# Twelve-stage decoder on 8 cores: one routine for self- and cross-attentions of width 8, other first loads, layer norm in halves

## The diff under test

- `self_attention` and the width-8 use of `cross_attention` become one `narrow_attention` with the kinds rope, prior and cross. The cross kind has 4 stacks of 4 heads; its keys of one head are padded from 77 to 78 columns.
- The stack matrix (the 0/1 pattern that spreads a head over its 32 rows) is no longer loaded with the weights (2048 columns). A pattern of 512 columns is part of the constants, and ScalarE makes the four stacks' matrices from it with four copies, each scaled by a 0/1 column.
- The queries for the transposed scores are the kept stack times a float32r identity (before: two products with the spread matrices), and the row maxima are turned in float32r (before: minima in float32).
- Signs: the scores are no longer negated, minima become maxima, and the factor 8**-0.5 moves into the exponential.
- In the kinds prior and cross the rounded part is taken straight from PSUM with the bias in the same operation.
- In cross the keys' part is made before the layer norm's transposes, GpSimd makes the four masked copies of the keys of each stack, and the order of TensorE's work is interleaved by stack.
- Layer norm: the variance and power operations work on two row tiles at once; the power waits for all x tiles at the end. `WARM`, the number of products that TensorE does in an opening while it waits for x, goes from 2 to 1 in every stage that uses the default.
- First loads: X and the constants first and alone waited for; then the first stage's weights in another order of columns; rows, context and indices are loaded while stage 0 runs.

```diff
-WARM = 2
+WARM = 1
@@ Norm
-            t = step - 2
-            if 0 <= t:
-                dve.wait_ge(chain.sem, joined[t])
-                dve.tensor_scalar(core.ln_var[:, t:t + 1], core.ln_mv[:, t, 1:2], 1e-5, None, ALU.add).then_inc(self.var_ready, 1)
+        for half in self.halves:
+            for t in range(half.start, half.stop):
+                dve.wait_ge(chain.sem, summed[t])
+                chain.done(dve.bn_aggr(core.ln_mv[:, t, :], core.ln_stats[:, t, :]))
+            chain.wait()
+            dve.tensor_scalar(core.ln_var[:, half], core.ln_mv[:, half, 1], 1e-5, None, ALU.add).then_inc(self.var_ready, 1)
...
+                pool.tensor_tensor(rstd[:, half], var[:, half], core.const("minus_half")[:, half], ALU.pow).then_inc(self.rstd_ready, 1)
+        pool.wait_ge(self.xn_ready, self.nt)
@@ narrow_attention, GpSimd
+                if cross:
+                    pool.wait_ge(ku_kept, 1)
+                    for j in range(NSTACK):
+                        for g in range(STACK):
+                            pool.tensor_scalar(KS[:, j, g, :], KU[:, j, :], stack_of[:, g:g + 1], shift_row[:, g:g + 1],
+                                               ALU.mult, ALU.add).then_inc(k_headed, 1)
@@ TensorE
+                if cross:
+                    st.arrive(pe)
+                    pe.matmul(ps_s[:, 1, 0:SCE], st.piece("wk"), core.ctxT[:], start=True, stop=True).then_inc(k_made, 1)
+                    values()
+                    norm.tensor(pe, ps_m, ps_p[:, 3, :])
+                    pe.wait_ge(spread_kept, NSTACK)
+                    pe.wait_ge(k_low, 1)
+                    for j in range(NSTACK):
+                        stack_product(pe, ps_p[:, j, 0:SCE], j, 1, high_k, low_k).then_inc(k_stacked, 1)
+                    pe.wait_ge(norm.xnT_ready, 1)
+                    pe.matmul(ps_s[:, 0, 0:NQ], st.piece("wq"), norm.xnT[:], start=True, stop=True).then_inc(q_made, 1)
+                    pe.wait_ge(ku_kept, 1)
+                    pe.wait_ge(q_low, 1)
+                    for j in range(NSTACK):
+                        stack_product(pe, bank_q(j), j, 0, high_q, low_q).then_inc(q_stacked, 1)
...
-                    for part, src in enumerate((high, low_part)):
-                        pe.matmul(ps_m[:, 0:NQ], spread[:, j, 0, part, :], src[:, 0, 0:NQ], start=(part == 0), stop=False)
-                    pe.wait_ge(shifted, (j + 1) * EACH)
+                    pe.matmul(ps_m[:, 0:NQ], identr[:], QS[:, j, :], start=True, stop=False)
+                    pe.wait_ge(taken, (j + 1) * EACH)
...
-                        ins = pe.matmul(ps_m[:, t * P:(t + 1) * P], low[:, j % 2, t, :], ident, start=False, stop=(t == nq - 1))
+                        ins = pe.matmul(ps_m[:, t * P:(t + 1) * P], top[:, j % 2, t, :], identr[:], start=False, stop=(t == nq - 1))
...
+                if cross:
+                    scores_until(EACH + LEAD)
+                    shift_queries(0)
+                    for j in range(NSTACK):
+                        scores_T(j, 0, 0)
+                        scores_until((j + 2) * EACH)
+                        scores_T(j, 0, 1)
+                        if j >= 1:
+                            weigh(j - 1, 0)
+                        if j >= 2:
+                            turn_sums(j - 2)
+                        if j + 1 < NSTACK:
+                            shift_queries(j + 1)
+                        scores_until((j + 2) * EACH + LEAD)
+                    turn_sums(NSTACK - 2)
+                    weigh(NSTACK - 1, 0)
@@ ScalarE
+                for j in range(NSTACK):
+                    act.activation(spread[:, j].rearrange("p i a n -> p (i a n)"), core.const("spread"), ACT.Copy,
+                                   scale=row_of[:, j:j + 1]).then_inc(spread_kept, 1)
                 st.arrive(act)
-                if rope:
-                    act.activation(causal[:], st.piece("causal"), ACT.Copy).then_inc(masks_kept, 1)
-                    act.activation(causalT[:], st.piece("causalT"), ACT.Copy).then_inc(masks_kept, 1)
-                    act.wait_ge(core.stack_loaded, 16)
-                act.activation(spread[:].rearrange("p j i a n -> p (j i a n)"), st.piece("stack"), ACT.Copy).then_inc(stack_kept, 1)
+                if cross:
+                    act.wait_ge(k_made, 1)
+                    high_k_of(ps_s[:, 1, 0:SCE])
+                    act.wait_ge(k_stacked, NSTACK)
+                    act.activation(KU[:], ps_p[:, :, 0:SCE], ACT.Copy).then_inc(ku_kept, 1)
                 norm.scalar(act, ps_m)
@@ build
-                sp.wait_ge(loaded, 6 * 16)
+                sp.wait_ge(x_loaded, 16)
+                sp.wait_ge(consts_loaded, 16)
```

More of the change, by code:

```diff
@@ L74 @@
                       ("x3_bo", D), ("f3_br", E))
[L76 to L82, removed]
+WIDTHS = [NROPE, NATT8, NFF0, NFAVOR, NATT64, NFF1, NTALK, NATT8, NFF2, NPRIOR, NATT8, NFF3]
 class Core:
@@ L169, in __init__ @@
         self.st, self.x, self.nt = st, x, x.shape[1]
+        self.halves = [slice(t, t + 2) for t in range(0, self.nt, 2)]
         self.xnT = st.sb("xnT", [P, self.nt * P])
@@ L212, in second_deviation @@
         core = self.st.core
[L213 to L217, removed]
-            chain.wait()
[L219 to L223, removed]
+        for n, half in enumerate(self.halves):
+            var2, rstd = core.ln_var2[:, half], core.ln_rstd[:, half]
+            dve.wait_ge(self.rstd_ready, n + 1)
+            chain.done(dve.tensor_tensor(var2, core.ln_mv[:, half, 1], rstd, ALU.mult))
+            chain.wait()
+            chain.done(dve.tensor_tensor(var2, var2, rstd, ALU.mult))
+            chain.wait()
+            dve.tensor_scalar(var2, var2, 1e-5, None, ALU.add).then_inc(self.var_ready, 1)
+        for n, half in enumerate(self.halves):
+            dve.wait_ge(self.rstd_ready, len(self.halves) + n + 1)
+            chain.done(dve.tensor_tensor(core.ln_rstd[:, half], core.ln_rstd[:, half], core.ln_rstd2[:, half], ALU.mult))
         chain.wait()
@@ L228, in gpsimd @@
         core = self.st.core
[L229 to L234, removed]
+        ways = ((core.ln_var, core.ln_rstd), (core.ln_var2, core.ln_rstd2))[:rounds]
+        n = 0
+        for var, rstd in ways:
+            for half in self.halves:
+                n += 1
+                pool.wait_ge(self.var_ready, n)
+                pool.tensor_tensor(rstd[:, half], var[:, half], core.const("minus_half")[:, half], ALU.pow).then_inc(self.rstd_ready, 1)
+        pool.wait_ge(self.xn_ready, self.nt)
     def tensor(self, pe, bank, idle=None, warm=WARM):
@@ L392, in kept_stack, with stack_product, bank_k @@
-        def kept_stack(engine, j):
-            engine.wait_ge(stacked_a, j + 1)
-            engine.wait_ge(stacked_v, 1)
-        def by_head(bank):
+        stack_of, shift_row, row_of = (core.const(n) for n in ("stack_of", "shift_row", "row_of"))
+        def stack_product(pe, out, j, key, high, low):
+            pe.matmul(out, spread[:, j, key, 0, :], high[:], start=True, stop=False)
+            return pe.matmul(out, spread[:, j, key, 1, :], low[:], start=False, stop=True)
+        def bank_k(j):
+            return ps_p[:, 2 * (j % 2), 0:NK]
@@ L447, in _ @@
-                if rows["bv"]:
-                    pe.matmul(ps_o[:].rearrange("p (t d) -> p t d", t=NT), core.ones[:, :],
-                              core.row(rows["bv"]).unsqueeze(1).to_broadcast([1, NT, D]), start=True, stop=False)
-                for t in range(NT):
-                    ins = pe.matmul(ps_o[:, t * P:(t + 1) * P], norm.xnT[:, t * P:(t + 1) * P], st.piece("wv"),
-                                    start=rows["bv"] is None,
-                                    stop=rows["bv"] is None or t == NT - 1)
@@ L454, in _, with values @@
-                ins.then_inc(v_made, 1)
-                for i in (1, 0):
-                    for _ in range(WARM_OPEN[1 - i]):
-                        pe.matmul(ps_s[:, 0, :], ident, st.w[:, 0:S], start=True, stop=True)
-                    stack(pe, i, 0)
-                for i in (1, 0):
-                    stack(pe, i, 1)
+                def values():
+                    source = core.ctxT if cross else norm.xnT
+                    if rope:
+                        pe.wait_ge(core.late_loaded, 16)
+                    n = 1 if cross else NT
+                    if rows["bv"]:
+                        pe.matmul(ps_o[0:KR, 0:n * D].rearrange("p (t d) -> p t d", t=n), core.ones[:, 0:KR],
+                                  core.row(rows["bv"]).unsqueeze(1).to_broadcast([1, n, D]), start=True, stop=False)
+                    for t in range(n):
+                        ins = pe.matmul(ps_o[0:KR, t * D:(t + 1) * D], source[:, t * KR:(t + 1) * KR], st.piece("wv"),
+                                        start=rows["bv"] is None, stop=rows["bv"] is None or t == n - 1)
+                    ins.then_inc(v_made, 1)
@@ new lines, in _ @@
+                if cross:
+                    st.arrive(pe)
```

(92 more changed lines are left out.)

445 lines of the change are left out of this document (231 added, 214 removed).

## The computation

```python
def narrow(x, source, wq, bq, wk, bk, wv, bv, wo, bo, add, mask):   # d = 8, 16 heads
    n = layernorm(x)                       # eps 1e-5
    q, k, v = heads(n @ wq + bq), heads(source @ wk + bk), heads(source @ wv + bv)
    s = q @ k.T / sqrt(8) + add            # layer 3 self: add = lambda * gaussian
    s = where(mask, -inf, s)               # layer 0 self: causal, q and k rotated (rope)
    return x + merge(softmax(s) @ v) @ wo + bo
# layer 0: self (rope, causal) and cross; layer 2: cross; layer 3: self (gaussian) and cross
# cross: source = ctx (77 rows); self: source = n (512 rows)
```

## Baseline

| | |
|---|---|
| time, median of 3 runs | 1090.61 us (1084.49 to 1103.11) |
| the profiled execution's own time | 1091.24 us |
| its span on the slowest core | 1088.8 us (cores 1059.2 to 1088.8) |
| granted TensorE clock, mean of each core | 0.879 to 0.913 |
| busy, share of the span | PE 86%, weight loads 67%, DVE 62%, ACT 39%, POOL 30% |
| L233, power of the layer norm | 48 times, 549 ns each |
| L1106 maximum in the 8-wide and 64-wide cross stages | 28 times, 794 ns each |
| L1250, L1265 (feed-forward products), chain that ended last | 1% each, no line above that |

### Its profile

The page is one execution under the profiler, slowest core; times in us unless marked ns, Lnnn a source line. Parts: engine busy times, 40 slices in busy tenths (PEclk is TensorE's granted clock), DMA queues, the critical chain, the costliest instruction groups (busy, mean ns, idle before and its releaser), DMA issues. The chain is left out here.

```text
span 1088.8 us, 16631 instructions; the slowest of 8 cores (1059.2 to 1088.8 us)
## 1 busy us (share of the span) xinstructions
PE 932.5 (86%) x5322; PEld 726.7 (67%) x5322; DVE 678.0 (62%) x2560; ACT 424.8 (39%) x1000; POOL 330.8 (30%) x582
## 2 busy tenths in 40 slices
PE   5998888889899787787787987899999889979878
PEld 2675667558679565566565766677777668948567
DVE  2643555538422189999999999996770641254254
ACT  2653333323243345444343434333231234464233
POOL 2002042230120116446455455644351221030213
PEclk8998989989999889996898988867557979999878
DMA  4003001040110000000000000000000320000300
GB/s 115 1 2 116 1 22 48 31 154 2 52 61 1 11 1 1 1 1 1 1 1 1 1 2 2 1 1 1 1 2 1 158 87 1 1 10 2 127 5 6
DMA packets 2823, 28.06 MB, mean 26 GB/s; under 512 B 561, under 2 KB 817, under 8 KB 1586
## 3 DMA queue, kind: packets, MB, share of 16 engines
q1 hardware_dynamic: 2738, 27.01, 6.8%
HBM read 26.88 MB, written 0.13 MB: 25 GB/s over the span
## 5 line engine op out<-in xcount | busy, mean ns | idle before, releaser
L2302 DVE MAX8 top<-arena_even 128x8 f32<-128x192 f32 (+30 forms) x473 | 162.7, 384 | 0.0
L2307 DVE MATCH_REPLACE8 arena_even<-top,arena_even 128x264 f32<-128x264 f32 (+46 forms) x409 | 152.8, 379 | 0.0
L2080 PE MATMUL ps_c<-arena_odd 128*128 128x128 f32 (+1 forms) x448 | 90.0, 338 | 18.6 <-ACT AT L2217 11.6
L233 POOL TENSOR_TENSOR ln_rstd<-ln_var,consts 128x1 f32<-128x1 f32 x48 | 25.2, 549 | 237.0 <-DVE ln_var L193 237.0
L2080 PEld LDWEIGHTS ps_c<-arena_odd 128*128 128x128 f32 (+1 forms) x448 | 62.8, 197 | 34.6 <-issue 17.4
L1427 DVE SCALAR_TENSOR_TENSOR X<-ps_y,cw,X 128x128 f32<-128x128 f32 x90 | 25.4, 344 | 83.7 <-PE ps_y L1265 83.7
L2197 ACT ACTIVATE arena_odd<-Dk,nb 128x264 f32<-128x264 f32 (+31 forms) x64 | 36.0, 563 | 99.3 <-POOL Dk L2002 99.1
L2000 POOL TENSOR_SCALAR Dk<-Dt,kth 128x520 f32<-128x520 f32 (+24 forms) x25 | 49.3, 1973 | 71.6 <-DVE kth L2318 71.6
L2009 POOL TENSOR_TENSOR rden<-den,consts 128x1 f32<-128x1 f32 x64 | 35.7, 558 | 104.8 <-ACT arena_odd L2197 90.6
L2058 PE MATMUL ps_m<-arena_even 128*128 128x264 f32 (+55 forms) x112 | 50.9, 544 | 14.2 <-ACT arena_even L2171 14.1
L2002 POOL TENSOR_TENSOR Dk<-Dt,Dk 128x264 f32<-128x264 f32 (+31 forms) x64 | 55.9, 873 | 5.3
(11 more groups left out here) (401 smaller groups left out, 2294.9 us busy)
## 6 DMA issues: line engine op xcount, KB each, us to landing
arena_even<-w_dram SPq DMA_DIRECT2D x1, 4180.0 KB, 12.3
arena_odd<-w_dram SPq DMA_DIRECT2D x1, 4100.0 KB, 13.3
arena_odd<-w_dram SPq DMA_DIRECT2D x1, 3460.0 KB, 11.0
arena_even<-w_dram SPq DMA_DIRECT2D x1, 3076.0 KB, 10.5
arena_even<-w_dram SPq DMA_DIRECT2D x1, 2944.0 KB, 10.2
arena_odd<-w_dram SPq DMA_DIRECT2D x1, 2306.0 KB, 8.4
arena_even<-w_dram SPq DMA_DIRECT2D x1, 2057.5 KB, 7.6
arena_even<-w_dram SPq DMA_DIRECT2D x1, 1025.5 KB, 7.7
```

The source lines that it names most:

```text
L2080: ins = pe.matmul(ps_c[0:r, n % 2, x * P:(x + 1) * P], A[:, g % 4, cols], post[:, g % 4, :], start=True, stop=True)
L2302: dve.max(eight(g, r, half), source(g, r, half)).then_inc(step[g % 2], 1)
L2307: dve.match_replace(source(g, 1, half), eight(g, r, half), source(g, r, half), -BIG).then_inc(step[g % 2], 1)
```

## Timing with the edit

Change in run time: +1.7%.

The changed kernel takes 1109.2 us (median of 4 runs, 1107.9 to 1110.2) against 1096.9 for the kernel before on the same chip; the ratio is 1.017, 95% interval 1.014 to 1.020: slower by 1.7%.

A forecast was written before the change was run, and what follows sets the result against it. The prediction took the kernel as a chain of twelve stages with barriers, where only savings on a stage's own chain count. Savings of 4 + 8 + 3 + 4 = 19 us gave about 1071 us, range 1057 to 1085.

The forecast's parts named there:

- the strongest way to the other side: Cross stages become a serial ping-pong of TensorE and ScalarE, clock stays lower for longer in the openings: 1100 us; slower by over 2% 0.05.
- The class that it held most likely: Whole kernel: time within 2% of before, chance 0.53.
- One warm-up fewer gives about 0.5 us.: Stage openings: with the halved power operations, about 0.5 us saved in each of eight to ten stages, 4 us taken.
- Two powers for four: Layer norm: fewer powers (2.10 us before) and one warm-up fewer save 5 us at best, 4 taken.
- Cross stages, 36.5 us instead of 40.3.: Middle cross stage: falls from 40.3 to 36.5 us, so 4 us less in each of the two full stages.
- opening to first scores: Middle cross stage: first scores at about 10 us after its opening, against 8.1 before.
- to the first exponential: Middle cross stage: about 4 us before the first exponential.
- four stacks of exponentials: Middle cross stage: ScalarE sets the pace, 3.1 us per stack plus about 1.0 waiting for TensorE; four stacks 16.4 us.
- tail: End of the middle cross stage: 6 us.
- No gain: Third cross stage, on half the rows: same latencies on half the work, so nothing saved.
- The first stage: 4 us less: First stage: 3 us from the stack matrix's load wait and copy (at most 4.3), 1 from the shorter first load.
- the 3 for the shift by identity: Two self-attentions: one product and some float32 transposes fewer per stack, an estimated 3 us saved over both.

## Looking back

### Why the prediction was wrong

It said 1071 us, 19 less than before, and the kernel became slower, by 1.7% (1.4 to 2.0). Its sum took TensorE's durations (1.06 us for weighing, a wait of 1.0) from rows at the higher clock and let the clock stay there; that the clock could stay low in the openings was named as the strongest way to the other side, and stood in no term of the sum. The class that it held most likely, within 2% of before, did come out, but by luck: with the other sign and by the mechanism that the sum left out.

- **Main cause.** The change leaves TensorE less to do in the openings and tails of the cross stages and in the opening of stage 9, and its clock drops to the 1.2 GHz level there. In stage 7, the middle cross stage, TensorE was busy for 2.2 instead of 3.9 of the first 4 us, and the clock read 0.50 for the next 12 us and for the last 16. The three cross stages (the last one with the feed-forward behind it) lose 30.2 us by the medians of the cores, of about 35 that the median core lost. Filler products in these stages alone (products whose result nobody reads), with no other edit, took the ratio to before from 1.017 to 1.001 (0.991 to 1.011), stage 7 from 51.4 to 42.1 us, and gave back 19.7 of the 30.2 us; with a shorter opening beside them 25.9 came back.
- **Which part of the change does it.** The old kernel with one warm-up instead of two has a ratio of 1.022 (1.006 to 1.038), so the missing product alone can do it. It does not always: in the changed kernel with the old cross routine, which also has one warm-up, the ratio was 1.002, the first cross stage took 40.5 us and lost nothing, and the middle one took 39.2 to 47.9 us by core. The new cross routine alone can do it too: with the second warm-up put back the changed kernel still has 1.014 (1.001 to 1.027), and the third cross stage with the feed-forward behind it takes 73.2 us, where the old kernel takes 62.1 with two warm-ups and 62.6 with one.
- **"One warm-up fewer gives about 0.5 us."** Wrong in sign. Stage 9, a self-attention, went from 69.0 to 73.8 us in the changed kernel, to 73.4 in the old one with one warm-up, and back to 70.0 in the changed one with two, so that nearly all of its loss is the warm-up. The key product of its opening takes 1.10 us in the timeline of before and 2.04 in that of after:

```profile
960.35 1.10 PE L444 MATMUL ps_p<-xnT,arena_odd 128*128 128x512 f32 x2 [0.56 <-ACT xnT L253]
```

```profile
964.86 2.04 PE L471 MATMUL ps_p<-xnT,arena_odd 128*128 128x512 f32 x2 [0.42 <-ACT xnT L250]
```

  In its first stretches of 4 us (the granted clock is the third number from the end) the clock reads 1.00 and 1.00 before, 0.82 and 0.50 after:

```profile
955.70:959.70 4.00, 3.37 (x10) 1.46 (x10) 2.85 (x16) 3.58 (x5) 2.10 (x4) 1.00 0.22 68
959.70:963.70 4.00, 3.44 (x14) 1.67 (x14) 1.37 (x3) 2.38 (x5) 2.28 (x4) 1.00 0.00 0
```

```profile
960.10:964.10 4.00, 2.58 (x8) 1.36 (x8) 2.72 (x14) 3.99 (x7) 1.36 (x2) 0.82 0.22 66
964.10:968.10 4.00, 3.58 (x7) 1.63 (x7) 1.27 (x3) 1.61 (x4) 2.10 (x4) 0.50 0.01 4
```

- **"Two powers for four"** in the layer norm, part of the same 4 us. The two powers take 1.36 us instead of 2.10 of GpSimd, but the first starts later, as it waits for two tiles: in stage 9 the last tile of xn is done 3.42 us after the opening, 3.48 before. No gain came of it.
- **Cross stages, 36.5 us instead of 40.3.** The terms of the forecast add up to 36.4. Here they are for stage 7, in us; the last two columns are the changed kernel with filler products, and with these and a shorter opening (ScalarE makes the spread copies after the rounded keys, and xnT before the copy of the spread keys):

| term | forecast | changed kernel | fillers | fillers, shorter opening |
|---|---|---|---|---|
| opening to first scores | 10 | 15.5 | 11.8 | 10.7 |
| to the first exponential | 4 | 5.7 | 5.7 | 5.2 |
| four stacks of exponentials | 16.4 | 15.5 | 15.0 | 14.5 |
| tail | 6 | 14.8 | 9.5 | 9.5 |
| sum | 36.4 | 51.4 | 42.0 | 39.9 |

  The pace by ScalarE was right: 4.02 us from the second to the third stack, 4.1 forecast, and 5.8 to the last one. The opening was mis-sized, and not by the clock alone. I put the spread copies and the key split ahead of xnT on ScalarE, but left out that VectorE stands still for them before it normalises x (the rounded keys are there 3.2 us after the opening, and VectorE starts on x at 3.5), and that ScalarE waits for the keys' stack products and copies the spread keys before xnT (2.3 us between the end of the transposes and the start of xnT). With ScalarE's order changed, and no fillers, VectorE starts on x at 2.2 us, xnT follows the transposes at once and comes at 4.0 us instead of 7.5; the first scores come at 12.9 instead of 15.5. The tail had no row behind it, and was mis-sized too: before, most of it was hidden behind the last units, tile by tile; now weighing, sums, turning, division, turning and output follow each other for all rows at once, and take 9.5 us even at the higher clock.
- **"No gain" in the third cross stage.** It is the worst in proportion: 9.9 us lost with the feed-forward behind it, and alone it went from 25.4 to 36.6 us, with the clock on the slowest core at 0.57 in the first 4 us and at 0.50 in all the rest. With half the rows TensorE has still less to do; fillers gave back 4.0 us and the shorter opening with them 3.5 more.
- **The first stage: 4 us less, and a share of the 3 for the shift by identity.** It ends 7.3 us earlier by the medians of the cores, as the engines start at 6.0 instead of 7.9 us and xnT comes at 12.3 instead of 17.3: right in kind. How much of the rest is the shift by identity no run separates. It could perhaps have won more, which was not tried: GpSimd now waits for the weights before the powers of the layer norm, and x stands still for them. On core 7:

```profile
10.35 1.38 POOL L230 TENSOR_TENSOR ln_rstd<-ln_var,consts 128x2 f32<-128x2 f32 x2 [9.91 <-DMA arena_even<-w_dram]
11.08 1.28 DVE L195 TENSOR_SCALAR xn<-X,ln_mv,ln_rstd 128x128 f32<-128x128 f32 x4 [4.25 <-POOL ln_rstd L230]
...
13.00 0.60 ACT L250 ACTIVATE xnT<-ps_m 128x512 f32<-128x512 f32 x1 [3.62 <-PE ps_m L240]
```

  The powers wait for a load that they don't need: the variances were there at 6.84 us, 3.5 before. VectorE waits 4.25 us for the powers.
- **Open.** Stage 6 (talking heads and top-k), whose code is the same but for its opening, is 7.8 us longer by the medians of the cores, but it lies between 450 and 490 us over cores and runs of all kernels; no run isolates it. How the small losses in stages 3 and 4 (1.8 and 2.6 us) divide between one warm-up and the earlier stages' clock was not tried beyond the two runs that changed the number of warm-ups.

### What to carry to other kernels

Price a change that takes work off TensorE twice: at the clock of the rows, and at half of it wherever the engine would then stand idle between short products; if the second sum is slower than before, the saved work is worth less than the clock. A warm-up product is part of the timing of the whole stage behind it, so take it out only with a run for that line alone. When an operation moves ahead of others in an engine's order, follow what its result lets other engines do first, here VectorE's wait for the rounded keys while the powers for x were ready, and then ScalarE's wait for the keys' products while the transposes of x were done.

### What the runs showed of the hardware that was not expected

- A single 512-column product more or less in each opening can tip the clock for what follows: in the old stage 7, with TensorE busy for 3.90 or 3.84 of the first 4 us, the clock of the third 4 us read 1.00 or 0.50, and the stage took 40.5 or 46.3 us by the medians of the cores (40.3 to 44.7 and 44.1 to 48.3 over them).
- In stage 7 of the changed kernel the clock fell although TensorE's waits between products were all short: it read 1.00 in every stretch of 1 us from 828 to 843 us and 0.50 in the one from 844 to 845, and the longest wait in that time was 1.80 us, before the first transpose.
- The cores of one execution fall into different clock histories with the same code: with ScalarE's order changed in the cross stages (spread copies after the rounded keys, xnT before the copy of the spread keys) stage 7 took 44.4 us on six cores and 50.0 on two, and with the old cross routine in the changed kernel 39.2 us on one core and 47.9 on another.
